# Attention beside a channel mix: one lot of value products per group, receptance beside keys, transposes by 64-row tiles, inverses by way of device memory, and their products on GpSimd

**Profiler page.** The page is one execution under the profiler, slowest core; times in us unless marked ns, Lnnn a source line. Parts: engine busy times, 40 slices in busy tenths (PEclk is TensorE's granted clock), DMA queues, the critical chain, the costliest instruction groups (busy, mean ns, idle before and its releaser), DMA issues. The chain is left out here.

```text
span 1607.7 us, 46736 instructions
## 1 busy us (share of the span) xinstructions
PE 1528.0 (95%) x16896; PEld 1137.7 (71%) x16896; DVE 1407.9 (88%) x5106; ACT 1086.7 (68%) x1480; POOL 1139.6 (71%) x1641
## 2 busy tenths in 40 slices
PE   4899999999999999999999999999999999999975
PEld 3677777777777777777777777777777777777743
DVE  6889998999999999999999899989998999899871
ACT  3376776677777667777667777666776766677752
POOL 5568777677777777877777777776787777787641
PEclk9999999999999999999999999999999999999997
DMA  4324445433444433444543344443344454244411
GB/s 135 81 69 106 96 115 122 111 81 87 105 109 117 118 98 79 104 98 115 122 114 83 82 99 113 119 116 89 79 106 106 116 121 102 71 103 99 102 30 41
DMA packets 92710, 159.09 MB, mean 99 GB/s; under 512 B 30016, under 2 KB 62912, under 8 KB 92480
## 3 DMA queue, kind: packets, MB, share of 16 engines
q1 hardware_dynamic: 92480, 156.10, 40.7%
HBM read 18.61 MB, written 16.78 MB: 22 GB/s over the span
## 5 line engine op out<-in xcount | busy, mean ns | idle before, releaser
L607 DVE CUSTOM_DVE_ANT_0 top<-top,causal 128x512 f32<-128x512 f32 (+3 forms) x2048 | 947.7, 519 | 140.3 <-PE top L698 137.1
L513 ACT ACTIVATE probs<-score 128x1024 f32<-128x1024 f32 x640 | 656.8, 1026 | 283.0 <-PE score L716 276.1
L413 POOL TENSOR_SCALAR_AFFINE_SELECT probs<-probs 128x256 f32<-128x256 f32 (+1 forms) x896 | 415.2, 485 | 302.0 <-ACT probs L513 299.7
L698 PE MATMUL top<-k_stack,q_stack 63*128 63x512 f32 (+3 forms) x2048 | 519.4, 339 | 22.3 <-DVE maxes L607 22.2
L698 PEld LDWEIGHTS top<-k_stack,q_stack 63*128 63x128 f32 x2048 | 321.4, 186 | 174.9 <-DVE maxes L607 108.8
L716 PE MATMUL score<-q_stack,k_stack 64*128 64x512 f32 (+3 forms) x2048 | 418.5, 335 | 10.6 <-ACT probs L513 6.3
L740 PE MATMUL attn<-probs,v_ones 128*17 128x512 f32 (+3 forms) x4096 | 332.5, 443 | 0.9 <-POOL probs L413 0.9
L716 PEld LDWEIGHTS score<-q_stack,k_stack 64*128 64x128 f32 x2048 | 274.8, 186 | 43.9 <-ACT probs L513 27.9
L607 DVE DVE_READ_ACCUMULATOR2_ANT maxes<- 128x1 f32 x2048 | 288.9, 141 | 0.0
L793 PE MATMUL bank<-w_o,mix_k 64*128 64x256 f32 x1536 | 158.1, 285 | 14.7 <-POOL mix_k L379 12.9
L740 PEld LDWEIGHTS attn<-probs,v_ones 128*17 128x17 f32 x4096 | 93.4, 98 | 106.4 <-issue 78.5
(11 more groups left out here) (76 smaller groups left out, 2065.0 us busy)
## 6 DMA issues: line engine op xcount, KB each, us to landing
q_stack<-split_a SPq DMA_DIRECT2D x192, 256.0 KB, 4.5
k_stack<-split_b SPq DMA_DIRECT2D x192, 256.0 KB, 6.1
x_in<-x SPq DMA_DIRECT2D x32, 512.0 KB, 3.9
o_c<-o_cols SPq DMA_DIRECT2D x256, 64.0 KB, 2.3
out<-total SPq DMA_DIRECT2D x32, 512.0 KB, 2.9
q_stack<-shifts SPq DMA_DIRECT2D x512, 2.0 KB
dens<-o_cols SPq DMA_DIRECT2D x128, 8.0 KB
o_inv<-dens SPq DMA_DIRECT2D x64, 16.0 KB
```

The source lines that it names most:

```text
L413: ins = nc.gpsimd.affine_select(out=view, in_=view, compare_op=ALU.is_ge, fill=0.0, base=0, pattern=[[0, view.shape[1]], [1, P]], channel_ ...
L513: nc.scalar.activation(probs[:, (NS * b + j) % NPB, :, :], score[:, :, :], ACT.Exp).then_inc(exp_done, 1)
L607: ins = nc.vector.tensor_tensor_reduce(out=part, in0=part, in1=causal[:, SEQ - keys:SEQ], scale=1.0, scalar=LOWEST, op0=ALU.add, op1=ALU.m ...
L698: ins = nc.tensor.matmul(top[u][:, at:at + keys], q_stack[side][rows_of, at_pair, tile * P:(tile + 1) * P], k_stack[side][rows_of, at_pair ...
```

**Timings so far.**

- time, median of 3 runs: 1623.82 us (1623.49 to 1624.02)
- profiled execution: 1609.57 us, span 1607.7 us
- TensorE (PE) busy: 1528.0 us, 95%
- VectorE (DVE) busy: 1407.9 us, 88%
- GpSimd (POOL) busy: 1139.6 us, 71%
- ScalarE (ACT) busy: 1086.7 us, 68%
- granted TensorE clock, mean: 0.985
- one turn: from the transposes at 799.94 us to those at 847.41 us: 47.47 us
- lot of three steps at 842.31 us, of two at 846.42 us: 1.49 us, 1.05 us
- eight transposes at 847.41 us: 1.09 us

**Computes.**

```python
# per batch of 32, x is [512, 256], 16 heads of 16 channels
xn = layernorm(x)                                  # no affine part
q, k, v = per-head projections of xn               # 16 heads, d_k = 16
scores = q @ k.T * 0.25, causal mask, softmax
attn_out = einsum("hdv,bhsv->bsd", o_w, attn @ v)
x_prev = xn shifted down by one row (zeros first)
xr = mu_r * xn + (1 - mu_r) * x_prev
xk = mu_k * xn + (1 - mu_k) * x_prev
r = sigmoid(xr @ W_r.T)
k_act = square(relu(xk @ W_k.T))
out = x + attn_out + r * (k_act @ W_v.T)
```

**Patch.**

- `LOTS` goes: each group has one lot of five steps, issued at the end of the group's last step (4, 9, 14, 19), after that step's projections.
- The tables of work are new. The upper half of the keys' second part (`kf` 1) is issued with the lower half of the receptance's first part (`r` 0), in step 5, and every half has a partner. Steps 3, 7, 8, 14 and 19 have no projection.
- The transposes of x are 16 for a batch, each from 64 partitions and 128 columns, alternately in the two halves of the array, where there were 8 from 128 partitions; a wait separates the first eight from the second eight, which write the other bank.
- The inverses of the denominators go from SBUF to a tensor in device memory and come back spread over 16 partitions each, by two DMAs; before, two DMAs put them in one partition of 16 and a shuffle of VectorE spread them.
- The product of attention sums and inverses (`mult`) moves from VectorE to GpSimd.

```diff
--- before.py
+++ after.py
@@ -65,83 +65,87 @@
                 2: [(0, pair, 2), (SEQ // 2, pair + 1, 2)]}[kind]
 
 
-    LOTS = [(g * GS + a, g * GS + z) for g in range(GROUPS) for a, z in ((0, 2), (2, 5))]
-    NL = len(LOTS)
-    LAG = 2
-    lot_of = [n for n, (a, z) in enumerate(LOTS) for _ in range(a, z)]
+    NL = GROUPS
 
 
 
     PE_WORK = {
         0: [(("v", 0, 1), ("k", 1, 1))],
-        2: [(("v", 1, 1), ("v", 0, 1))],
-        3: [(("kf", 0, 1), ("v", 1, 1)), (("kf", 1, 1), ("kf", 0, 1))],
-        4: [(None, ("kf", 1, 1))],
-        7: [(("r", 0, 1), None)],
-        8: [(("xT", 0, 2), ("xT", 0, 2)), (("xT", 1, 2), ("xT", 1, 2))],
-        9: [(("r", 1, 1), ("r", 0, 1))],
+        1: [(("v", 1, 1), ("v", 0, 1))],
+        2: [(("kf", 0, 1), ("v", 1, 1))],
+        4: [(("kf", 1, 1), ("kf", 0, 1))],
+        5: [(("r", 0, 1), ("kf", 1, 1))],
+        6: [(("r", 1, 1), ("r", 0, 1))],
+        9: [(("xT", 0, 2), ("xT", 1, 2))],
         10: [(("wv", 0, 1), ("r", 1, 1))],
-        12: [(("wv", 1, 1), ("wv", 0, 1))],
-        14: [(("op", 0, -1), ("wv", 1, 1)), (("op", 1, -1), ("op", 0, -1))],
+        11: [(("wv", 1, 1), ("wv", 0, 1))],
+        12: [(("op", 0, -1), ("wv", 1, 1))],
+        13: [(("op", 1, -1), ("op", 0, -1))],
         15: [(("q", 0, 2), ("op", 1, -1))],
-        17: [(("q", 1, 2), ("q", 0, 2))],
-        19: [(("k", 0, 2), ("q", 1, 2)), (("k", 1, 2), ("k", 0, 2))],
+        16: [(("q", 1, 2), ("q", 0, 2))],
+        17: [(("k", 0, 2), ("q", 1, 2))],
+        18: [(("k", 1, 2), ("k", 0, 2))],
     }
     ACT_WORK = {
...
-        3: [("copy", 3, -1), ("v", 0, 1)],
...
-        8: [("copy", 0, 0), ("square", 1, 1)],
...
-        11: [("hi_o", 0, -1), ("r", 0, 1), ("r", 1, 1)],
...
-        13: [("copy", 1, 0), ("hi_o", 1, -1)],
+        1: [("copy", 3, -1), ("hi_k", 1, 1), ("k", 1, 1)],
...
+        6: [("kf", 1, 1), ("copy", 0, 0)],
...
+        11: [("hi_o", 0, -1), ("hi_o", 1, -1), ("r", 1, 1)],
+        12: [("copy", 1, 0)],
...
-        18: [("copy", 2, 0)],
...
+        17: [("copy", 2, 0), ("q", 0, 2)],
...
     }
     DVE_WORK = {
...
-        6: [("recip", 0, -1)],
-        8: [("spread", 0, -1)],
-        9: [("mult", 0, -1)],
...
-        11: [("mult", 1, -1)],
...
+        4: [("stats", 1, 2), ("turned", 2, 0), ("stats", 2, 2), ("stats", 3, 2), ("moments", 1, 2), ("moments", 2, 2), ("moments", 3, 2), ("ln", 0, 2), ("recip", 0, -1)],
...
     }
     POOL_WORK = {
...
+        9: [("lo_square", 0, 1), ("lo_square", 1, 1), ("mult", 0, -1), ("mult", 1, -1)],
...
     }
 
 
     NR = 3
-    SLOTS = [begun for j in range(NS) for begun, _ in PE_WORK.get(j, []) if begun]
+    SLOTS = [slot for j in range(NS) for begun, finished in PE_WORK.get(j, [])
+             for slot in ([begun, finished] if begun and begun[0] == "xT" else [begun] if begun else [])]
     bank_of = {
-        ("v", 0): 1, ("v", 1): 2, ("kf", 0): 1, ("kf", 1): 0, ("r", 0): 0, ("xT", 0): 1, ("xT", 1): 2, ("r", 1): 1,
-        ("wv", 0): 2, ("wv", 1): 0, ("op", 0): 1, ("op", 1): 2, ("q", 0): 0, ("q", 1): 1, ("k", 0): 2, ("k", 1): 0,
+        ("v", 0): 2, ("v", 1): 1, ("kf", 0): 2, ("kf", 1): 0, ("r", 0): 2, ("r", 1): 0, ("xT", 0): 2, ("xT", 1): 1,
+        ("wv", 0): 2, ("wv", 1): 1, ("op", 0): 2, ("op", 1): 1, ("q", 0): 0, ("q", 1): 2, ("k", 0): 1, ("k", 1): 0,
     }
 
     def has(batch):
@@ -200,6 +204,7 @@
         rstd = sb("rstd", [P, TILES], f32)
         minus_half = sb("minus_half", [P, TILES], f32)
         dens = sb("dens", [P, HALF], f32)
+        inv_rows = nc.dram_tensor("inv_rows", [HEADS, SEQ], f32, kind="Internal").ap()
 
         score = ctx.enter_context(nc.psum_tensor("score", [P, 2, SEQ], f32))
         top = [ctx.enter_context(nc.psum_tensor(f"top{n}", [P, SEQ], f32)) for n in range(2)]
@@ -220,12 +225,12 @@
         filled = {(kind, m): sem(f"filled_{kind}{m}") for kind, m, _ in SLOTS}
         drained = {(kind, m): sem(f"drained_{kind}{m}") for kind, m, _ in SLOTS}
         halved = {(kind, m): sem(f"halved_{kind}{m}") for kind, m, _ in SLOTS if kind != "xT"}
+        crossed = sem("crossed")
         x_hi, x_split, apart_ready, mix_summed, mix_hi, mix_split = (
             sem("x_hi"), sem("x_split"), sem("apart_ready"), sem("mix_summed"), sem("mix_hi"), sem("mix_split"))
         qk_hi, act_hi, squared, act_split = sem("qk_hi"), sem("act_hi"), sem("squared"), sem("act_split")
 
-        o_inv_cleared, den_in, o_in, o_inv_in, o_inv_spread = (
-            sem("o_inv_cleared"), sem("den_in"), [sem(f"o_in{e}") for e in range(2)], sem("o_inv_in"), sem("o_inv_spread"))
+        den_in, o_in, inv_rows_in, o_inv_in = sem("den_in"), [sem(f"o_in{e}") for e in range(2)], sem("inv_rows_in"), sem("o_inv_in")
         o_scaled, o_hi, o_split = sem("o_scaled"), sem("o_hi"), sem("o_split")
         inv_ready, stored = sem("inv_ready"), sem("stored")
         q_stacked, k_stacked = sem("q_stacked"), sem("k_stacked")
@@ -287,7 +292,7 @@
 
                 e, c = g // 2, g % 2
                 sp.wait_ge(o_copied, GROUPS * p + g + 1)
-                wait(sp, o_inv_in, 32 * p)
+                wait(sp, inv_rows_in, 16 * p)
                 sp.dma_start(dens[HALF * c + 32 * e:HALF * c + 32 * (e + 1), :], o_cols[DH::32, g, :]).then_inc(den_in, 16)
 
             def move_heads(p, e):
@@ -298,13 +303,16 @@
                     r = HALF * e + DH * quad
                     sp.dma_start(o_c[r:r + DH, :, :], o_cols[32 * quad:32 * quad + DH, 2 * e:2 * e + 2, :]).then_inc(o_in[e], 16)
 
-            def move_inverses(p):
+            def spread_inverses(p):
                 sp.wait_ge(inv_ready, p + 1)
-                if early(p, 1):
-                    sp.wait_ge(o_inv_cleared, 1)
+                wait(sp, o_inv_in, 32 * p)
+                sp.dma_start(inv_rows[:, :], dens[:, :]).then_inc(inv_rows_in, 16)
+                move_heads(p, 1)
+                sp.wait_ge(inv_rows_in, 16 * (p + 1))
                 wait(sp, o_scaled, CH * p)
                 for c in range(CH):
-                    sp.dma_start(o_inv[0::DH, c, :], dens[HALF * c:HALF * (c + 1), :]).then_inc(o_inv_in, 16)
+                    sp.dma_start(o_inv[:, c, :], inv_rows[8 * c:8 * c + 8, :].unsqueeze(1).to_broadcast([8, DH, SEQ])
+                                 ).then_inc(o_inv_in, 16)
 
             def move_shifts(p, g, parity):
                 sp.wait_ge(maxes_turned[g % 2], 2 * p + g // 2 + 1)
@@ -325,8 +333,7 @@
                 if has(b):
                     move_shifts(b, 2, parity)
                 if has(b - 1):
-                    move_inverses(b - 1)
-                    move_heads(b - 1, 1)
+                    spread_inverses(b - 1)
                 if has(b):
                     move_dens(b, 0)
                     move_shifts(b, 3, parity)
@@ -359,6 +366,7 @@
                     nc.gpsimd.tensor_tensor(rstd[:, :], var_eps[:, :], minus_half[:, :], ALU.pow).then_inc(rstd_ready, 1)
 
                     if has(p - 1):
+                        pool.wait_ge(filled["xT", 0], p)
                         pool.wait_ge(filled["xT", 1], p)
                 if kind == "rows":
                     pool.wait_ge(rstd_ready, p + 1)
@@ -374,6 +382,11 @@
                     wait(pool, mix_summed, MIXES * (p - 1) + CH + m + 1)
                     nc.gpsimd.tensor_tensor(apart[:, m, :], x_cols[:, m, 2:SEQ + 2], x_cols[:, m, 1:SEQ + 1],
                                             ALU.subtract).then_inc(apart_ready, 1)
+                if kind == "mult":
+                    for e in range(2):
+                        pool.wait_ge(o_in[e], 16 * 4 * (p + 1))
+                    pool.wait_ge(o_inv_in, 32 * (p + 1))
+                    nc.gpsimd.tensor_tensor(o_c[:, m, :], o_c[:, m, :], o_inv[:, m, :], ALU.mult).then_inc(o_scaled, 1)
                 if kind == "lo_o":
                     pool.wait_ge(o_hi, CH * p + m + 1)
                     nc.gpsimd.tensor_tensor(mix_k[:, 1, m, :], o_c[:, m, :], mix_k[:, 0, m, :].bitcast(f32),
@@ -502,13 +515,13 @@
                 if kind == "copy":
                     wait(act, den_in, 16 * GROUPS * p)
                     wait(act, o_in[m // 2], 16 * 4 * p)
-                    act.wait_ge(lot_done, NL * p + 2 * (m + 1))
+                    act.wait_ge(lot_done, NL * p + m + 1)
                     nc.scalar.copy(o_cols[:, m, :], attn[:, :]).then_inc(o_copied, 1)
 
             def exps(b, j):
 
                 turns, at = divmod(NS * b + j - NPB, NS)
-                wait(act, lot_done, NL * turns + lot_of[at] + 1)
+                wait(act, lot_done, NL * turns + at // GS + 1)
                 act.wait_ge(score_filled, NS * b + j + 1)
                 nc.scalar.activation(probs[:, (NS * b + j) % NPB, :, :], score[:, :, :], ACT.Exp).then_inc(exp_done, 1)
 
@@ -555,17 +568,6 @@
                 if kind == "recip":
                     dve.wait_ge(den_in, 16 * GROUPS * (p + 1))
                     nc.vector.reciprocal(dens[:, :], dens[:, :]).then_inc(inv_ready, 1)
-                if kind == "spread":
-
```

(131 more changed lines are left out.)

**Outcome.** New time over old: 1.0468, so slower.

The change made the kernel slower: 1700.8 us median (1693.48 to 1704.23) against 1623.86 us, ratio 1.0468 (95% interval 1.0434 to 1.0503).

A forecast was written before the change was run, and what follows sets the result against it. TensorE's issue order was taken as the bound, busy 95% of the span. A turn's terms summed to 46.5 us against 47.47, 32 us over 32 turns, plus a little for fewer VectorE waits: 1590 us, range 1562 to 1622.

The forecast's parts named there:

- the shuffle and the products that leave VectorE: On VectorE: the shuffle of the inverses, 45.3 us, and the products by them, 56.0 us, of 1407.9 us busy, would go.
- the products that come to GpSimd: On GpSimd: about 1.28 us each, 82 us in all; with 29% idle there, taken as off the path.
- steps 3, 7 and 8: In each turn: these hold neither projection nor lot, against one such step before; 1.71 us each, 5.1 us together.
- The gain of TensorE's own work: Per turn of one batch, 20 steps: 46.5 us after the change, 1.0 less than 47.47; 32 us over 32 turns.
- pairing the two single halves: On TensorE: a half alone took 1.50 us, a pair 1.61 us; pairing these two saves about 1.4 us a turn.
- The sum of a turn: All steps of a turn after the change, added: 46.5 us, 1.0 less than 47.47.
- the thirteen steps with a pair: Steps of a turn in which TensorE issues a pair of halves: 2.05 us each, 26.7 us together.
- The four steps with a lot: Step 4, pair and lot, 4.6 us; step 9, transposes and lot, 4.1; steps 14 and 19, 3.0 each.
- the three empty ones: Steps 3, 7 and 8 of a turn, with neither projection nor lot: 1.71 us each, 5.1 us together.
- What VectorE would give back: TensorE's weight loads waited 108.8 us for VectorE's maxima; some goes, a little gain, but much is the step's own chain.
- The way to a slower kernel that the prediction held strongest: Lots wait for their own step's mask, GpSimd's queue longer: 0.5 us at four lots, near 1640 us; slower 0.18.

**Why the prediction was wrong.**

The prediction was 1590 us, a gain of 34 us, and the kernel took 1700.8 us, a loss of 77 us (ratio 1.0468, interval 1.0434 to 1.0503). Two causes of like size, each shown by a run, carry 64 of the 77 us: a write to device memory and the read back, which the prediction gave no term (33 us), and the lower TensorE clock behind two steps that it made nearly empty, priced as if at full clock (31 us). The forecast gain of 34 us did not come either (point 3).

**1. The way of the inverses by device memory: 33 us.** The prediction priced the shuffle and the products that leave VectorE and the products that come to GpSimd, and called that off the path. It gave the write to memory and the read back no term at all. With inverses and products put back as before, the kernel took 1668.2 us. With only the products back on VectorE it took 1704.0 us, and with the inverses straight and the products still on GpSimd 1667.3 us. So the engine of the products is of no matter, as the prediction said, and the way of the inverses is the cost.

The write to memory is issued about 2 us after the reciprocals and lands 5.0 us later at the median, and only then may the read be issued; from its issue to the first product it takes another 5.5 us at the median (in one turn from 840.33 to 845.88 us). The products then start 12.6 us after the reciprocals, where 10.4 us was early enough, and end at 15.2 us. ScalarE casts them in its step 11, ahead of an exponential, and TensorE's next scores wait for that exponential: step 12 took 4.17 us, and 2.67 with the old way, about the 1.4 us that each turn took more without low clock (49.08 us against 47.65). No run moved the casts behind that exponential, so what the same transfers cost with the casts in another place is open.

The 5.0 us are not what a write to device memory takes here; by the landing times they are mostly a wait behind other transfers, though no run moved the write in this kernel. Six transfers of 256 KB to `k_stack` are issued on the same queue shortly before it, and the write lands 0.2 us after the last of them at the median. In the last two turns no batch is ahead and no such transfer is issued, and the write lands in 1.5 us. In the kernel before with the same transfers put in, the write is issued when most of the six have landed. The landings of the write, shortest, median and longest, in the kernel after and in that one:

```profile
DMA to landing us min/median/max: 1.5/5.0/5.5
```

```profile
DMA to landing us min/median/max: 1.5/2.1/3.5
```

The old way's two transfers inside SBUF, issued behind the same six, landed about 4.5 us later, so that wait is common to both ways. What the new way adds is the second transfer: 5.1 us from issue to use also in the last turn, with no transfer to `k_stack` ahead of it (1677.27 to 1682.36 us), where the old way had a shuffle. The Trainium skill, "DMA: Bandwidth & Descriptors", section "Anatomy of one DMA — SWDGE (gpsimd) path", says of transfers issued by GpSimd that most of the fixed cost is the wait for the target memory to confirm the last byte, and that device memory is the heaviest target. These are issued by SyncE, and no run here shows that part by itself: with none of the `k_stack` transfers ahead, 32 KB to device memory landed in 1.5 us, while 64 KB inside SBUF (`o_c<-o_cols`) took 2.3 us at least.

**2. The clock behind two empty steps: 31 us.** The prediction counted steps 3, 7 and 8, which have neither projection nor lot, at 1.71 us each, from a step that ran at full clock, and took full clock for all that follows. Steps 7 and 8 come one after the other. In 23 of 31 turns the granted clock fell to 0.50, that is to 1.2 GHz, most often right behind them, through transposes and lot; in one of these turns TensorE had been busy 1.17 and 1.07 of 1.90 us in the two. The proof is a kernel that does more work in less time: on top of the inverses as before, eight matmuls of no use in each of the two steps took the kernel from 1668.2 to 1636.9 us. The steps stayed 1.90 us long, a turn without low clock stayed at 47.65 us, and low clock in 31 turns went from 81 to 9.5 us. The Trainium skill, "TensorE: Matmul & The Clock Gate", section "HAM oscillation — how this bites in real kernels", tells of waits between bursts of matmuls after which each burst starts at the lower clock, again and again. The trace agrees in that the lower clock comes back turn after turn, but TensorE's work is hardly broken off here: with the inverses as before no gap in it in the middle turns was longer than 0.8 us, and low clock was still granted for 81 us.

**3. The gain of TensorE's own work was mis-sized: 1.0 us a turn was forecast, none came.** TensorE did get less to do, by more than the 1.4 us a turn that pairing the two single halves was to save, but it is idle for as long instead. One turn without low clock of the kernel before, and one with the inverses as before (length, then the busy times):

```profile
826.78:874.24 47.46, 46.61 (x531) 35.01 (x528) 43.40 (x160) 33.81 (x47) 35.54 (x51) 1.00 0.44 103
```

```profile
857.26:904.79 47.53, 44.42 (x540) 34.47 (x536) 43.65 (x160) 33.26 (x46) 35.41 (x52) 1.00 0.44 103
```

TensorE is busy 2.2 us less and idle 2.3 us more. The sum of a turn was 46.5 us; with the inverses as before and full clock it measured 47.65 us, against 47.34 us before. Counted as the prediction counted, from a step's first maximum to the next step's, the thirteen steps with a pair failed most: 28.0 us, not 26.7, the four longest 2.4 to 2.7 us each; some wait for VectorE to empty the gate's bank, 0.37 us a turn. The four steps with a lot took 15.1 us, not 14.7, and the three empty ones 4.6 us, not 5.1. Part of the pause of an empty step falls behind the next step's first maximum: counted from first scores to first scores, the three take 1.85 to 2.0 us each.

**4. What VectorE would give back did not come.** It is busy 67 us less, but TensorE's waits for its maxima did not fall: 109 us ahead of weight loads and 22 us ahead of matmuls before, 92 us and 67 us after. In the middle turns all of them stand at the start of steps 4, 8 and 9, right behind the empty ones, where nothing is left to hide the chain of maxima.

**5. The way to a slower kernel that the prediction held strongest was the wrong one.** It had every lot wait for its own step's mask, 0.5 us at each of four lots. The lots waited 2.7 us for masks in the whole run. Splitting them again, two a group and two steps later, took the kernel with the inverses as before from 1668.2 to 1776.8 us, as lots and projections then met in the same steps.

**6. The ends of the run were not summed.** The last turn went from 38.3 to 51.2 us, and the first exponential came 7 us later. In the last turn no batch is left to project, and lots, maxima and scores leave TensorE little to do: its mean clock there was 0.67, against 0.96 before. With the inverses as before and the matmuls in steps 7 and 8, more matmuls of no use in the last turn brought its clock from 0.67 to 0.91 and the turn from 50.7 to 45.8 us, and the kernel from 1636.9 to 1632.9 us, two times whose intervals overlap. The rest of that turn, and the later start, were not taken apart.

The sum in medians: 1700.8 us, less 33 for the inverses, less 31 for the clock behind the empty steps, less about 4 for the clock of the last turn, is 1632.9 us, against 1620 to 1624 us before. By the profiles the last 9 to 13 us are the rest of the last turn, the later start, and 0.3 us a turn (the profiled run of the kernel before is 14 us under its median, so between the profiles it is 22 us); no run undid them, and what the table of projections and the transposes by 64 rows do by themselves was not tested. The two causes are not independent. At full clock the transfers cost 1.43 us in each of 31 turns, 44 us, but with them in place the low stretches cost 19 us and without them 33 us, so that 30 us are left of the 44 in these turns. And with the transfers still there, filling the empty steps made the kernel slower, 1716.7 us, because the low clock then came behind the wait for the inverses, busy 1.57 of 4.60 us, where nothing hid it.

The transfers and the products on GpSimd cost time under the old tables too: put into the kernel before, the two together took it to 1679.1 us, ratio 1.0357 (1.0323 to 1.0390). That run does not divide the cost between them.

**What to carry to other kernels.**

Give each transfer of a change a term of its own, with what stands ahead of it on its queue, its landing time, its wait for the transfer before it and the first reader behind it in engine order, also where it replaces work of an idle engine. Read a median landing time beside its shortest: here they were 5.0 and 1.5 us, and the difference was the queue. When projections are moved between steps, look for steps in a row that leave TensorE partly idle: here they cost their wait and then the lower clock in the work behind them, and a few matmuls of no use there show within one run whether that is so. Where two waits can draw the low clock, take both away together, since one alone may only move it.

**What the runs showed of the hardware that was not expected.**

- Behind two steps with TensorE busy 1.17 and 1.07 of 1.90 us the granted clock was 0.50, in most turns and not in all; behind the same steps filled to 1.90 of 1.90 us it stayed at 1.00.
- Sixteen more matmuls of 256 columns a turn, put into the two empty steps, made the kernel 31 us faster (1668.2 to 1636.9 us).
- One low stretch cost 0.6 us of a turn where a wait behind it hid part of it, and 1.4 to 1.7 us where none did.
- The same write of 32 KB from SBUF to device memory took 5.0 us to land behind six transfers of 256 KB on its queue, 2.1 us with most of these landed, and 1.5 us with none ahead (medians of 32 in two kernels, and the last two turns).
